# Two-layer graph network: plan, weight fold, norm and masks in one block, half of the attribute split moved beside an unrolled projection

## The diff under test

- One block, `prepare`, holds the plan, the masks, the weight fold and the norm. It takes no second barrier between them. Its scratch tiles lie in the room of the projection's table.
- The loads of weights and nodes are issued during the order check, half from SyncE's queue, half from ScalarE's.
- The 24 counting passes and the 24 passes that give a tile to each step become one comparison with the last edge of each chunk and two small products on TensorE.
- The neighbours' keys of the masks come from two more transposes, not from a store to DRAM and two loads.
- The biases' parts go out in 9 small transfers, the gate's in 12 as before, the latter now behind the keys.
- Four of the eight attribute blocks are split in this block, from a ring of three buffers. The other four are split beside the first projection, whose ScalarE and GpSimd programs take a part of a block after each tile. The projection's block ends when all stores have landed.
- `project` is unrolled over the 25 tiles; the copy into `hs` is gone, the first layer's transposed tiles are written where they are kept, and the middle part is cast on GpSimd, not VectorE.

```diff
+class Weights:
+    def __init__(self, c, st, a):
...
+        self.loads = [
+            (self.w2[:], a[pre + "msg_w2"].rearrange("(k p) n -> p k n", p=P)),
...
+        self.landed = 16 * len(self.loads)
+def check_order(nc, c, a, w):
...
+            for to, of in w.loads[0::2]:
+                sp.dma_start(to, of).then_inc(w.s_in, 16)
+        @block.scalar
+        def _(act):
+            whole = (TILES - 1) * P
+            act.dma_start(c.x[:, 0:TILES - 1, :], a["x"][0:whole, :].rearrange("(t p) d -> p t d", p=P)
+                          ).then_inc(w.s_x, 16)
...
+            for to, of in w.loads[1::2]:
+                act.dma_start(to, of).then_inc(w.s_in, 16)
...
+def prepare(nc, c, a, w, stack, room):
...
         @block.sync
...
+                stack.load(sp, attr)
             edge_sources(nc, c, sp, load, (src, dst, attr))
+            sp.wait_ge(s_split, 5)
+            for n in range(3):
+                for layer in range(3):
+                    sp.dma_start(c.b_parts[n:n + 1, layer, :], b_part[layer:layer + 1, n, :]).then_inc(s_parts, 16)
+            stack.weights(sp)
+            sp.wait_ge(s_rows, 1)
+            sp.dma_start(c.local_dram.rearrange("(r s) -> r s", r=ROWS), local_row[:]).then_inc(s_out, 16)
+            sp.wait_ge(s_bg, 5)
             for n in range(3):
                 for i in range(4):
-                    sp.dma_start(c.bg_parts[n:n + 1, i, :], c.bg_part[:, n, :]).then_inc(s_bias, 16)
-            sp.wait_ge(s_bias, 16 * 12)
-            stack_weights(sp)
-            sp.wait_ge(s_rows, 2)
-            sp.dma_start(c.local_dram.rearrange("(r s) -> r s", r=ROWS), local_row[:]).then_inc(s_out, 16)
-            sp.dma_start(c.key_dram[1:1 + STEPS * P].rearrange("(r s) -> r s", r=ROWS), key_row[:]).then_inc(s_out, 16)
...
-            sp.wait_ge(s_out, 64)
-            sp.dma_start(key_prev[:], c.key_dram[0:STEPS * P].rearrange("(r s) -> r s", r=ROWS)).then_inc(s_shift, 16)
-            sp.dma_start(key_next[:], c.key_dram[2:2 + STEPS * P].rearrange("(r s) -> r s", r=ROWS)
-                         ).then_inc(s_shift, 16)
+                    sp.dma_start(c.bg_parts[n:n + 1, i, :], bg_part[:, n, :]).then_inc(s_bias, 16)
             sp.wait_ge(s_masked, 1)
...
         @block.scalar
         def _(act):
-            stack_act(act)
+            stack.act_tail(act)
+            act.wait_ge(s_cent, 1)
+            nc.scalar.activation(sq, c.h[:], ACT.Square).then_inc(s_sq, 1)
+            act.wait_ge(s_var, 1)
+            nc.scalar.activation(std[:], var[:], ACT.Sqrt).then_inc(s_std, 1)
+            stack.act_high(act, 0)
+            for n in range(STACK_FIRST):
+                if n + 1 < STACK_FIRST:
+                    stack.act_high(act, n + 1)
+                stack.act_mid(act, n)
+                if n:
+                    stack.act_store(act, n - 1)
+            stack.act_store(act, STACK_FIRST - 1)
         @block.vector
...
-            for t in range(TILES - 1):
-                need(dve, s_counted, t - 1)
-                v.tensor_scalar(junk[:, t % 2], endf[:], float(P * (t + 1)), 0.0, ALU.is_lt, ALU.add,
-                                accum_out=count[:, t:t + 1]).then_inc(s_counted, 1)
...
+            v.tensor_tensor(below[:], bound[:].unsqueeze(1).to_broadcast([P, KB, B]),
+                            closing.to_broadcast([P, KB, B]), ALU.is_gt).then_inc(s_below, 1)
+            dve.wait_ge(w.s_in, w.landed)
...
+            link(v.tensor_tensor(begin[:, 1:L], key_row[:, 1:L], key_row[:, 0:L - 1], ALU.not_equal))
+            link(v.tensor_tensor(begin[:, 0:1], key_row[:, 0:1], ps_src[0:ROWS, P - 1:P], ALU.not_equal))
...
-def project(nc, c, name, layer, heads, table_width, scale, table, keep_ht):
+def project(nc, c, name, layer, heads, table_width, scale, table, keep_ht, stack=None):
...
+        @block.scalar
...
+            for n in range(TILES + 2):
+                if n < TILES:
+                    keep(n)
+                if n >= 2:
+                    take(n - 2)
+                    if stack is not None:
+                        stack.act_between(act, n - 2)
+            if stack is not None:
+                stack.act_end(act)
         @block.gpsimd
         def _(pool):
...
+            for n in range(TILES):
+                pool.wait_ge(s_rest, n + 1)
+                nc.gpsimd.tensor_copy(table[:, n, 1, :], rest[:, n % GROUP, :]).then_inc(s_mid, 1)
+                if stack is not None:
+                    stack.pool_between(pool, n)
...
+class Stack:
...
+    def act_between(self, act, tile):
+        n, at = STACK_FIRST + tile // 5, tile % 5
+        if n < STACK_BLOCKS:
+            if at == 0:
+                self.act_high(act, n)
+            elif at == 2:
+                self.act_mid(act, n)
+            elif at == 4:
+                self.act_store(act, n)
```

More of the change, by code:

```diff
@@ L320, in edge_sources @@
         load(c.edges[0].rearrange("e o -> (e o)"), c.edges[1].rearrange("e o -> (e o)"), c.edges[2])
-def plan_and_stack(nc, c, src, dst, attr):
-    with Stage(nc, "stack") as st2, Stage(nc, "plan") as st:
-        load_stack, stack_weights, stack_pool, stack_act = stack_attributes(nc, c, st2, attr)
+def prepare(nc, c, a, w, stack, room):
+    src, dst, attr = a["src"], a["dst"], a["edge_attr_16"]
+    B = TILES - 1
+    with Stage(nc, "prep") as st:
         ends = st.sb("ends", [P, KB * P], I32)
@@ L352, in plan_and_stack, with borrow @@
-        mask = st.sb("mask", [ROWS, 4, MASK_ROW])
+        bound = st.sb("bound", [P, B])
+        below = st.sb("below", [P, KB, B])
+        turn = st.sb("turn", [B, 1])
+        taken = [0]
+        def borrow(rows, width):
+            lo = taken[0]
+            taken[0] += width
+            return room[0:rows, lo:lo + width]
+        pick = borrow(P, KB * STEPS).rearrange("p (k s) -> p k s", k=KB)
+        local, valid, tile, chunk = (borrow(P, STEPS) for _ in range(4))
+        dst_slot, upper = c.score[:, 0:STEPS], c.neg_local[:]
@@ new lines, in prepare @@
+        later = borrow(B, STEPS)
+        endf, startf = (borrow(P, KB * P) for _ in range(2))
+        key_row = borrow(ROWS, 4 * P)
+        w2t, u2t = (borrow(P, 2 * HM).rearrange("p (k n) -> p k n", k=2) for _ in range(2))
+        w23t = borrow(P, HM)
+        ag2t, ag3_wide, agb2 = (borrow(P, P) for _ in range(3))
+        b_rest = borrow(3, 4 * D)
+        key = st.sb("key", [P, STEPS + 2])
+        local_row = st.sb("local_row", [ROWS, 4 * P], BF16)
+        begin, last = c.start_big, c.last
@@ L353, in plan_and_stack @@
+        flag = st.sb("flag", [ROWS, 2])
+        flag8 = st.sb("flag8", [ROWS, 16])
+        mask = borrow(ROWS, 4 * MASK_ROW).rearrange("r (a m) -> r a m", a=4)
         edge_at = st.sb("edge_at", [ROWS, 2])
         resets = st.sb("resets", [ROWS, 2, 4])
[L355 to L366, removed]
+        bg = st.sb("bg", [1, D])
@@ new lines, in prepare @@
+        bg_rest = st.sb("bg_rest", [1, D])
+        bg_part = st.sb("bg_part", [1, 3, D], BF16)
+        b_part = st.sb("b_part", [3, 3, 4 * D], BF16)
+        sq = c.ht[:].rearrange("p t n -> p (t n)").rearrange("p (t d) -> p t d", t=TILES)
+        mean, var, std, rstd = (st.sb(n, [P, TILES]) for n in ("mean", "var", "std", "rstd"))
+        pt = [st.ps(f"turn{i}", [P, 4 * P]) for i in range(2)]
+        pa, px = st.ps("pa", [P, 4 * P]), st.ps("px", [P, 4 * P])
+        pw, pg, pu = pt[0][:, 0:HM], pt[0][:, HM:2 * HM], pt[1][:, 0:HM]
@@ new lines, in prepare @@
+        ps_dst, ps_src = st.ps("dst_ps", [P, 4 * P]), st.ps("src_ps", [P, 4 * P])
+        ps_row = [st.ps(f"row_ps{i}", [P, 4 * P]) for i in range(2)]
+        s_padded, s_edges, s_below, s_turn_col, s_later, s_tile = (
+            st.sem(n) for n in ("padded", "edges", "below", "turn_col", "later", "tile"))
+        s_picked, s_slots, s_local, s_turned, s_rows, s_out = (
+            st.sem(n) for n in ("picked", "slots", "local", "turned", "rows", "out"))
+        s_masked, s_kept, s_dve, s_cent, s_sq, s_var, s_std = (
+            st.sem(n) for n in ("masked", "kept", "dve_chain", "cent", "sq", "var", "std"))
@@ L367, in plan_and_stack @@
+        s_flag, s_flagt = st.sem("flag_s"), st.sem("flagt")
+        s_turn, s_flat, s_mm, s_mid, s_g, s_split, s_parts, s_bg, s_bias = (
+            st.sem(n) for n in ("turn", "flat", "mm", "mid", "g", "split", "parts", "bg", "bias"))
         block = st.block()
@@ L410, in _ @@
         def _(pool):
-            stack_pool(pool)
+            v = nc.gpsimd
+            stack.pool_zeros(pool)
+            pool.wait_ge(w.s_in, w.landed)
+            link = linker(pool, s_split)
+            link(v.memset(w.b_node[0:1, HM:2 * HM], 0.0))
+            link(v.tensor_copy(b_part[:, 0], w.b_node[:]))
+            link(v.tensor_tensor(b_rest, w.b_node[:], b_part[:, 0], ALU.subtract))
+            link(v.tensor_copy(b_part[:, 1], b_rest))
+            link(v.tensor_tensor(b_part[:, 2], b_rest, b_part[:, 1], ALU.subtract))
+            stack.pool_weights(pool)
```

(199 more changed lines are left out.)

530 lines of the change are left out of this document (187 added, 343 removed).

## The computation

```python
h = jnp.maximum(_layernorm(x), 0.0)                      # x [3125, 128] f32
x = x + L0(h, edge_attr_16, src, dst)                    # 50000 edges, sorted by dst
h = jnp.maximum(_layernorm(x), 0.0)
x = x + L1(h, edge_index)                                # two attention layers, 8 heads and 1 head

def L0(nodes, edges, senders, receivers):                # edges [50000, 16]
    feats = concatenate([edges, nodes[senders], nodes[receivers]])
    h = relu(feats @ msg_w1 + msg_b1)
    msgs = (h @ msg_w2 + msg_b2) @ msg_w3 + msg_b3
    g = relu(msgs @ ag_w1 + ag_b1)
    gate = ((g @ ag_w2 + ag_b2) @ ag_w3 + ag_b3)[:, 0]
    attn = softmax of gate over the edges of a receiver
    aggr = segment_sum(attn[:, None] * msgs, receivers)
    h = relu(concatenate([nodes, aggr]) @ up_w1 + up_b1)
    return (h @ up_w2 + up_b2) @ up_w3 + up_b3
```

## Where the time went without the edit

| | |
|---|---|
| median of 3 runs | 2406.8 us |
| profiled execution | 2406.22 us, span 2404.3 us |
| PE / PEld / DVE / ACT / POOL busy | 73 / 59 / 63 / 40 / 53 % |
| order check, first to last instruction | 4.1 to 11.9 us |
| weight fold and norm | 17.4 to 64 us |
| plan, masks and attribute split | 64.9 to 189 us |
| first projection | 189.4 to 233.7 us |
| projections of the two later layers, first to last | from about 1156 and 1774 us, about 46 us each |
| attributes loaded / parts stored | 8 x 390.6 KB / 8 x 1171.9 KB |

### Its profile

The page is one execution under the profiler, slowest core; times in us unless marked ns, Lnnn a source line. Parts: engine busy times, 40 slices in busy tenths (PEclk is TensorE's granted clock), DMA queues, the critical chain, the costliest instruction groups (busy, mean ns, idle before and its releaser), DMA issues. The chain is left out here.

```text
span 2404.3 us, 55569 instructions
## 1 busy us (share of the span) xinstructions
PE 1754.1 (73%) x11122; PEld 1420.1 (59%) x11123; DVE 1522.0 (63%) x4702; ACT 952.1 (40%) x2663; POOL 1281.1 (53%) x1385
## 2 busy tenths in 40 slices
PE   1106999999999599987756666677765676777773
PEld 1002888888888377766245555566633565666662
DVE  3715455555555699942657777777755777777675
ACT  0223333333333388833334334344433434334342
POOL 1321777777777000010177777777615777777770
PEclk9558999999999799999756787755566656555555
DMA  2222999999999388810155555555304444444441
GB/s 67 117 117 80 257 271 265 270 266 267 273 269 270 113 265 263 265 36 0 60 168 145 145 143 145 142 144 144 104 29 126 132 132 133 131 129 132 132 124 43
DMA packets 272133, 379.49 MB, mean 158 GB/s; under 512 B 101813, under 2 KB 171913, under 8 KB 270921
## 3 DMA queue, kind: packets, MB, share of 16 engines
q0 software_dynamic: 59904, 165.79, 25.7%
q1 hardware_dynamic: 180191, 146.56, 22.6%
q10 hardware_dynamic: 31929, 65.99, 7.3%
HBM read 287.34 MB, written 90.74 MB: 157 GB/s over the span
## 5 line engine op out<-in xcount | busy, mean ns | idle before, releaser
L1252 POOL DMA_INDIRECT edge_got<-gather_dram,edge_index x832 | 806.8, 970 | 290.8 <-issue 222.8
L1315 PE MATMUL edge_sum<-edge_got,edge_sum_hot 128*128 128x136 f32 (+1 forms) x1664 | 451.3, 420 | 245.5 <-DVE edge_got L1434 194.2
L1315 PEld LDWEIGHTS edge_sum<-edge_got,edge_sum_hot 128*128 128x128 f32 x1664 | 360.5, 298 | 288.8 <-issue 272.0
L1016 POOL DMA_INDIRECT score_got<-gather_dram,score_index x416 | 394.1, 947 | 170.6 <-issue 103.5
L1273 PE MATMUL edge_dst<-sums_table,edge_pick_hot 128*128 x2496 | 337.2, 291 | 81.9 <-DVE edge_prod L1376 61.6
L1273 PEld LDWEIGHTS edge_dst<-sums_table,edge_pick_hot 128*128 128x128 bf16 x2496 | 275.2, 133 | 133.0 <-issue 100.2
L1124 DVE TENSOR_TENSOR score_got<-score_dst,score_got 128x512 f32<-128x512 f32 x208 | 144.0, 692 | 261.7 <-PE score_dst L1049 249.0
L1376 DVE TENSOR_TENSOR edge_prod<-edge_dst,edge_got 128x512 f32<-128x512 f32 x208 | 143.6, 690 | 236.0 <-DMA edge_got<-gather_dram,edge_index 217.9
L1346 ACT ACTIVATE edge_away<-keep_node_row,keep_neg_local 128x128 f32<-128x128 f32 x832 | 265.1, 390 | 0.0
L1333 ACT ACTIVATE edge_weight_row<-edge_diff 128x128 f32<-128x128 f32 (+1 forms) x52 | 16.1, 309 | 581.1 <-DVE edge_diff L1423 581.1
L1075 PE MATMUL score_gate<-first_wg,score_hid_t 128*128 128x128 f32 x1664 | 236.9, 285 | 0.7 <-ACT score_hid_t L1097 0.7
(11 more groups left out here) (339 smaller groups left out, 2719.5 us busy)
## 6 DMA issues: line engine op xcount, KB each, us to landing
payload_dram<-score_got ACTq DMA_DIRECT2D x208, 257.0 KB
agg_pay<-payload_dram SPq DMA_DIRECT2D x208, 257.0 KB
edge_pick_hot<-hot_dram SPq DMA_DIRECT2D x208, 128.0 KB
score_local<-local_dram SPq DMA_DIRECT2D x104, 128.0 KB
hot_dram<-score_hot SPq DMA_DIRECT2D x104, 128.0 KB
edge_got<-gather_dram,edge_index POOLq DMA_INDIRECT x832
score_attr<-attr_dram SPq DMA_DIRECT2D x416, 24.0 KB
attr_dram<-stack_parts ACTq DMA_DIRECT2D x8, 1171.9 KB
```

The costliest lines, as they stand in the source:

```text
L1016: nc.gpsimd.indirect_dma_start(got[:, k, j, :], None, c.gather_dram[layer][:, :], bass.IndirectOffsetOnAxis(ap=index[:, k // 2, k % 2 * 2 ...
L1252: nc.gpsimd.indirect_dma_start(got[:, k, j, :], None, c.gather_dram[layer][:, :], bass.IndirectOffsetOnAxis(ap=index[:, k // 2 % 6, at:at ...
L1315: last = nc.tensor.matmul(p_sum[k % 4][:, j * F:(j + 1) * F], sum_hot[:, k // 2 % 4, at * P:(at + 1) * P], got[:, k, j, D:W], start=True, ...
```

## A guess before measuring

Attribute transfers of about 95 us were the remaining floor before the scores, the first projection PE bound; 2406.8 - 86 (earlier scores) - 3 (later projections) = 2318 us, range 2301 to 2342.

## On the chip

Run time went down by 2.5%.

The changed kernel takes 2344.03 us (median of 4 runs, 2341.38 to 2350.63); the kernel before, beside it on the same chip, 2406.35 us. The ratio is 0.9746, with a 95% interval of 0.9725 to 0.9768: faster, by about 62 us. The prediction said 2318 us with a range of 2301 to 2342, so the direction was right and the size was not: it promised 89 us, and the time lies outside the range. The profiled span fell from 2404.3 to 2339.5 us.

A forecast was written before the change was run, and what follows sets the result against it.

The forecast's parts named there:

- nearly all of the gain would lie before the scores: Stages before the scores: scores start at 147 to 150 us against 235, 86 us less.
- The two later projections: The two projections after the scores start: stay PE bound, 1 to 2 us each by a shorter start, 3 together.
- the attribute transfers: Attribute loads and stores before the scores: 125 to 139 GB/s, DMA share of a third, about 95 us as remaining floor.
- The joint block's start: After the order check with the weights' issues, ending near 18 us: joint block starts near 24.
- The masks: In the joint block: ready at about 75 us, after VectorE's 23 of fold, some 15 of plan, 10 of masks, plus TensorE waits.
- The last part of the block: Joint block after the masks: SyncE's small transfers crawl behind loads and stores, so the end is at 95 us, not 80.
- Five tiles with one block of the split: First projection: ScalarE's casts and copies, 17 + 26 us, about 9.4 us for five tiles.
- The last store: First projection: last attribute store leaves at tile 20, 38 us in, and lands some 12 us later.
- TensorE's clock: First projection: the prediction has no term for it; it only calls the projection PE bound, 40 of 43 us busy.

## Afterwards

### Why the prediction was right in sign and too large

The main cause of the gain is the joint block: stages which stood one behind the other share one block, with fewer passes and another order of the small transfers. Weight fold, norm, plan and masks ran from 17.4 us to the start of the projection at 189.7 us; the joint block runs from 28.7 to 105.6 us. That is 84 us off the point where the first projection starts. The projection with half of the attribute split beside it then takes 66.4 us where it took 45.3, which gives 21 back. The scores start 62.9 us sooner, at 172.0 in place of 235.0 us, and that is the gain of the span but for 2 us.

How much of this is the joint block was measured. With the whole split kept in it, and none beside the unrolled projection, the scores start at 177.3 us, 57.7 us sooner than before. Moving half of the split beside the projection adds the other 5.2 us. The unrolled projection alone, put into the kernel before, took 0.5 us off the first projection and about 7 us off the whole kernel.

Inside the joint block the parts are known less well. Put back one by one, two of them are worth little: with the neighbours' keys sent through DRAM again the kernel took about 7 us more (8.3 us by the trace), with the loads issued in the joint block about 9 us more (6.5 us by the trace); by the ratios alone neither is clear of the noise. Three parts were not undone by themselves: the common block with its overlap of fold and plan, the shorter plan, and the order of SyncE's queue. Which of them gave how much stays open.

The shorter plan took about 25 us of VectorE's work away: two runs of 24 passes took 14.6 us (70.5 to 85.1) and 13.6 us, and what replaces them takes 3.3 us (38.9 to 42.1). What that is worth depends on the order of the stages, and both values are estimates. In the kernel before, a wait followed that did not hang on this work, so that taking it away there would have bought little. In the joint block VectorE is busy 53 of the first 56 us, so that putting it back would add most of the 25 us.

The queue shows in these lines of the kernel before:

```profile
122.22 0.68 DVE L466 COPY plan_key_row<-plan_row_ps 104x512 f32<-104x512 f32 x1
...
137.66 5.37 SPq L1848 DMA_DIRECT2D first_w_stack<-stack_w_part  x6
...
148.49 0.93 SPq L393 DMA_DIRECT2D key_dram<-plan_key_row  x1
```

The key rows were ready at 122.9 us, but SyncE reached their store only at 148.5: it waited 28.2 us for twelve small transfers to land, and 5.0 us for six more. So of VectorE's 48 us wait for the keys some 25 were this queue, and 23 the way to DRAM and back. Had one read the 48 us as the price of the keys, one would have been off by 40. The new order removes the queue whether or not the keys go through DRAM.

Point by point:

- That nearly all of the gain would lie before the scores was right. The two later projections were given 3 us together and gave 0.7 and 3.5.
- That the attribute transfers run at some 133 GB/s with a third of the DMA share and so need 95 us whatever computes them was right as a reading and wrong as a floor: from 85 to 97 us in the kernel after, with no engine computing, the share is 0.32 at 133 GB/s. A third of 16 is five engines, and with 112 and 13 rows in place of 125 the share rose from 0.30 to 0.65 over the same 12 us, and the kernel became 15 us faster, 2327.9 us. The Trainium skill ("DMA: Bandwidth & Descriptors", section "Why a DMA increments its semaphore by 16 and not by 1") states that a transfer is cut over the largest number up to 16 that divides the slowest dimension on both sides; by that rule 125 rows go over 5 engines and 112 over 16. The run with 112 and 13 rows agrees, with 210 GB/s in place of 110.
- The joint block's start was put at 24 us and came at 28.7. The order check waits for the end of all issues of its block, and ScalarE's ended at 23.1 us; its second load of the nodes alone took 8.1 us to issue, where it had taken 3.4.
- The masks were put at 75 us and were ready at 85: beside the late start, VectorE needed 56 us where 51 were given. Part of this is work that is held while GpSimd works. Three such operations in the timeline after:

```profile
50.41 1.87 DVE L557 TENSOR_SCALAR keep_chunk_at<-layer_room 1x416 int32<-1x416 f32 x1
...
55.18 1.76 DVE L570 TENSOR_SCALAR keep_neg_local<-layer_room 128x416 f32<-128x416 f32 x1
...
78.27 1.96 DVE L617 COPY layer_room<-first_start_big 104x512 f32<-104x512 f32 x1
```

  In the kernel before, these took 0.36, 0.38 and 0.43 us. Each now falls beside one of GpSimd's subtractions of 1.7 to 2.0 us, as does a fourth, of 128x416 values (1.87 for 0.37): about 6 us in these four. Two more from 60 to 64 us (1.76 for 0.38, 1.97 for 0.59) bring it to about 9. The Trainium skill ("SBUF — State Buffer", section "Who interferes with whom") states that VectorE and GpSimd share one pair of ports as an exclusive lock; by that rule a VectorE operation that needs the pair waits until GpSimd's ends. The trace agrees; no run here took GpSimd's part away by itself.
- The last part of the block, from the masks to the projection, was put at 20 us and took 20.7. The reason given, small transfers that crawl behind the stores, is confirmed: with the stores cut into 112 and 13 rows their issue took 0.59 us each in place of 1.5, and the projection started 9.4 us sooner. In all the projection started 10.6 us later than forecast.
- The step that failed most is the projection. Five tiles with one block of the split were priced at ScalarE's own work, 9.4 us; they took 12.0. ScalarE was busy 7.6 of the 12 us, less than was given, and waited 4.4 for GpSimd: its second group of casts needs GpSimd's first subtraction, and its store GpSimd's second, both placed directly before. The sum added the engine's work and left out the chain between the two. The last store was to leave 38 us after the projection's start and left after 51.4; from there to the scores 12 us were given and 15.0 taken. (95, 38 and 12 add up to 145; the forecast said 147 to 150.) From its start to the scores the projection was so given 52 to 55 us and took 66.4: 11 to 14 of the missing 23 us.
- A term put at nothing was TensorE's clock. The first four tiles ran at the lower of its two levels (granted clock 0.50 from 105 to 117 us, that is 1.2 GHz, after 29 us in which TensorE had nothing to do), at about 2.7 us a tile. The fourth tile was done 12.1 us after the start, where it had been 10.2 in the kernel before: 2 us.
- The projection with the split beside it has two limits of almost the same size, which hid each other. With the split's steps in later slots ScalarE's waits for GpSimd fell from 15.0 to 1.5 us and five tiles took 8.8 us at first; then 11.6 us of waits for the tiles' own stores came, five tiles took 12.0 again, and the time did not move (2341 us). With the wider transfers (112 and 13 rows) alone the chain stayed: waits for GpSimd of 11.7 us, 12.5 us for five tiles, 65 us in all. With both, five tiles took 8.8 us and the stretch 52.5, the size that was forecast for it, and the kernel 2317.8 us. That this is also the forecast's total of 2318 us is chance, as it took a change that was not in the forecast.
- TensorE's lower clock does not explain these times. With the wider transfers alone it was lower (0.71, and 0.81 in the changed kernel), but five tiles took 12.5 us at 0.60 as at 0.91, and in the changed kernel 12.0 at 1.00, against 8.8 at 1.00 with both. By an estimate from these steps (three times 0.5 us, and 0.3 at the start) the lower clock cost the run with the wider transfers about 2 of its 65 us.

### What to carry to other kernels

Count the rows of every large transfer before believing a rate. Here the rate stayed at a third of the DMA share whatever else went on; that was a matter of the transfer's shape, and one cut of 125 rows into 112 and 13 was worth 15 us. When work of one stage is laid beside another, price the chain between the engines (who waits for whose half of the same block), not the sum of each engine's work. And when removing a wait brings nothing, look at what wait took its place before dropping the idea: of two limits of nearly equal size, removing one shows little until the other is gone too.

### What the runs showed of the hardware

- A DMA queue's small transfers pay for others' large ones: the same twelve transfers of 256 bytes took 17.6 us to issue beside stores of 125 rows, 10.4 us with fewer of those stores left, and 7.5 us beside stores cut into 112 and 13 rows.
- In the projection a VectorE subtraction of 128x256 took 0.41 us alone and 1.9 us beside GpSimd's of 125x800, which had started just before and took its usual 1.7 us. The other order occurs too: beside a VectorE subtraction of 128x3200 that had started first (33.6 us, 3.85 us long), a GpSimd cast of 16x256 took 3.54 us, where the same cast took 0.39 alone. It ended at 37.7 us, VectorE's at 37.5. So either engine can be held until the other's instruction ends.
